# Repeated identity products on TensorE in the normalisations and the mixing, and another order in the mixing

### What does this kernel compute?

```python
x = x + _layernorm(sublayer(_layernorm(x)))
```

```python
gate_in = jnp.concatenate([hidden_states] + [stats(p) for p in paths], -1)
hmid = jax.nn.gelu(gate_in @ gate_w1.T + gate_b1, approximate=False)
logits = (hmid @ gate_w2.T + base_bias.reshape(-1)).reshape(B, L, H, P) / temp[None, None, :, None]
probs = jnp.maximum(jax.nn.softmax(logits, -1), floor_val)
probs = probs / probs.sum(-1, keepdims=True)
out = sum((probs[..., i, None] * p for i, p in enumerate(paths)))
out = out * jax.lax.rsqrt(jnp.mean(out * out, -1, keepdims=True) + 1e-05) * onorm_w
return out.reshape(B, L, -1) @ Wo.T
```

### What was edited?

`warm` multiplies the identity by itself, repeated to 512 columns, into a PSUM bank that is overwritten or not read afterwards. In a normalisation four such products follow the first group's round 1 statistics, one goes ahead of the transposes of each later group (of the last group only without router logits), and one follows the last transposes where there are no router logits. In the mixing, the first half's `hidden_x` waits for two of the path statistics, the second half's goes behind the turning of its statistics, four products follow at the end, and ScalarE takes the first half's exponentials ahead of the second half's copies.

```diff
+WARM = 4
+def warm(net, pe, bank, n):
+
+    for _ in range(n):
+        pe.matmul(bank, net.ident[:, :], net.ident[:, :].unsqueeze(1).broadcast_to([P, TB, P]), start=True, stop=True)
@@ norm_stage
             def _(pe):
+                turned, spare = (xt_ps[:, g, :].rearrange("p (t c) -> p t c", t=TB) for g in (0, B - 1))
+                pe.wait_ge(stats_ready[1].sem, stats_ready[1].at(1))
+                warm(net, pe, spare, WARM)
                 for g in range(B):
+                    if 0 < g < B - 1:
+                        warm(net, pe, spare, 1)
+                    elif g == B - 1 and not logits:
+                        pe.wait_ge(turned_act.sem, turned_act.at(1))
+                        warm(net, pe, turned, 1)
                     pe.wait_ge(normed[1].sem, normed[1].at(g + 1))
                     pe.wait_ge(normed_rest.sem, normed_rest.at(g + 1))
...
                     logits(pe, B - 1)
+                else:
+                    warm(net, pe, turned, 1)
                 if line:
                     line.tensor(pe)
@@ delta_mix_stage
             for half in range(HALVES):
                 g = 2 * half
-                for i in range(4 * half, 4 * half + 4):
-                    hidden_x(i)
+                if half == 0:
+                    pe.wait_ge(reduced.sem, reduced.at(2))
+                    for i in range(4):
+                        hidden_x(i)
                 pe.wait_ge(reduced.sem, reduced.at((half + 1) * NP))
                 turn_stats(g)
                 turn_stats(g + 1)
+                if half:
+                    for i in range(4, 8):
+                        hidden_x(i)
                 for i in range(4 * half, 4 * half + 4):
                     hidden_stats(i)
                 logits(g)
                 logits(g + 1).then_inc(gate_logits_ready.sem, 1)
+            pe.wait_ge(rms_summed.sem, rms_summed.at(1))
+            warm(net, pe, path_ps[:, 0, :].rearrange("p (t c) -> p t c", t=TB), WARM)
...
                 gelu(i)
             square(1, 2)
             square(1, 3)
+            exponentials(0)
             copy_stats(2)
             copy_stats(3)
-            exponentials(0)
             for i in range(4, 8):
                 gelu(i)
```

### What does the profiler show before the change?

How to read it: one execution, slowest core, us unless ns; L and a number is a source line. 1 busy time by engine, 2 the same in 40 slices (tenths; PEclk the granted TensorE clock), 3 DMA queues, 4 the chain that set the end, 5 groups by cost and what they waited for, 6 DMA issues and landing times. The chain is left out here.

```text
span 1588.1 us, 49016 instructions
## 1 busy us (share of the span) xinstructions
PE 1252.1 (79%) x19683; PEld 788.8 (50%) x19683; DVE 1069.9 (67%) x3488; ACT 785.8 (49%) x1377; POOL 386.5 (24%) x624
## 2 busy tenths in 40 slices
PE   4699999656999996999358999986487797469993
PEld 2144444431444444789232444454356784346993
DVE  5688887576788875335677888853464466765685
ACT  4166666650566666436422666666464455252233
POOL 3211111142111111535351111101123004016343
PEclk9599999865999997999675999997797797569997
DMA  3322221323222213021222222205122000031313
GB/s 99 114 79 78 79 80 38 129 64 120 76 80 80 82 39 117 31 80 37 85 96 93 81 84 83 79 9 34 26 99 56 3 0 2 1 135 41 90 33 90
DMA packets 81369, 108.08 MB, mean 68 GB/s; under 512 B 28922, under 2 KB 63418, under 8 KB 80032
## 3 DMA queue, kind: packets, MB, share of 16 engines
q1 hardware_dynamic: 59179, 62.02, 12.4%
q0 software_dynamic: 17744, 40.81, 9.3%
q10 hardware_dynamic: 4261, 2.72, 0.6%
HBM read 82.78 MB, written 24.71 MB: 68 GB/s over the span
## 5 line engine op out<-in xcount | busy, mean ns | idle before, releaser
L848 DVE CUSTOM_DVE_ANT_0 biased_scores<-scores_ps,bias_strip 128x512 f32<-128x512 f32 x768 | 498.6, 688 | 117.0 <-PE scores_ps L730 92.4
L821 ACT ACTIVATE probs_t<-scores_t_ps 128x1024 f32<-128x1024 f32 x384 | 392.8, 1023 | 173.4 <-PE scores_t_ps L782 173.1
L730 PE MATMUL scores_ps<-k_split,q_split 48*128 48x512 bf16 x768 | 282.8, 418 | 35.9 <-DMA q_split<-q_scr 21.1
L738 PE MATMUL scores_t_ps<-q_split,k_split 51*128 51x512 bf16 x768 | 252.1, 396 | 0.0
L801 PE MATMUL out_t_ps<-probs_t,v_head 128*32 128x128 f32 x6144 | 243.3, 274 | 0.1
L782 PE MATMUL scores_t_ps<-bias_rows,flip 96*32 96x512 bf16 (+14 forms) x3072 | 221.0, 360 | 0.0
L801 PEld LDWEIGHTS out_t_ps<-probs_t,v_head 128*32 128x32 f32 x6144 | 177.9, 110 | 49.3 <-issue 1.0
L730 PEld LDWEIGHTS scores_ps<-k_split,q_split 48*128 48x128 bf16 x768 | 67.4, 94 | 204.9 <-DVE neg_max L848 109.6
L261 POOL TENSOR_TENSOR x_res<-x_res,y_sub 128x512 f32<-128x512 f32 x32 | 40.8, 1276 | 251.3 <-ACT y_sub L236 251.3
L1033 POOL DMA_DIRECT2D bias_rows<-bias_parts_scr x48 | 33.2, 692 | 276.2 <-PE scores_t_ps L782 276.2
L782 PEld LDWEIGHTS scores_t_ps<-bias_rows,flip 96*32 96x32 bf16 x3072 | 46.6, 94 | 105.8 <-issue 105.8
(11 more groups left out here) (340 smaller groups left out, 2207.4 us busy)
## 6 DMA issues: line engine op xcount, KB each, us to landing
bias_strip<-bias_scr POOLq DMA_DIRECT2D x48, 448.0 KB, 3.8
bias_rows<-bias_parts_scr POOLq DMA_DIRECT2D x48, 186.0 KB, 5.2
slots<-in_slot_fill SPq DMA_DIRECT2D x2, 2405.0 KB, 14.2
q_split<-q_scr SPq DMA_DIRECT2D x93, 48.0 KB
k_split<-k_scr SPq DMA_DIRECT2D x90, 48.0 KB
q_scr<-parts SPq DMA_DIRECT2D x12, 256.0 KB, 2.2
k_scr<-parts SPq DMA_DIRECT2D x12, 256.0 KB, 2.8
paths<-in_fir SPq DMA_DIRECT2D x3, 1024.0 KB, 7.3
```

Source lines behind the costliest of these rows:

```text
L730: pe.matmul(s_ps[:, w, :], qs[u][rows, y * P:(y + 1) * P], ks[u][rows, y // TB * S:(y // TB + 1) * S], start=True, stop=True).then_inc(sco ...
L738: pe.matmul(st_ps[:, 2 * (g % 2) + w, :], ks[u][rows, y * P:(y + 1) * P], qs[u][rows, y // TB * S:(y // TB + 1) * S], start=True, stop=Fal ...
L821: ac.activation(probs[:, j % 2, kt, :, :], st_ps[:, 2 * (g % 2):2 * (g % 2) + 2, :], ACT.Exp, scale=-1.0).then_inc(probs_made.sem, 1)
L848: ve.tensor_tensor_reduce(out=biased[:, w, :], in0=s_ps[:, w, :], in1=reversed_row(strip[u], last), scale=1.0, scalar=3e38, op0=ALU.add, o ...
```

### How fast was the old version?

| what | value |
|---|---|
| median of three runs | 1589.32 us |
| the profiled execution, its own time | 1589.9 us |
| the profiled execution, its span in the trace | 1588.1 us |
| mean granted TensorE clock | 0.862 |
| TensorE matmuls busy | 1252.1 us (79%) |
| VectorE busy | 1069.9 us (67%) |
| ScalarE busy | 785.8 us (49%) |
| GpSimd busy | 386.5 us (24%) |

### Did it help?

The edit saved 0.95% of the run time.

| kernel | median of its runs (range) | ratio to before, 95% interval |
|---|---|---|
| before, beside it | 1588.38 us (1586.82 to 1589.69) | 1 |
| after | 1573.37 us (1570.40 to 1575.89) | 0.9905 (0.9890 to 0.9919) |

The kernel is 15.0 us faster by the medians. The profiled execution of after took 1574.08 us, with a span of 1572.3 us; before it was 1589.9 and 1588.1 us. The page of after: TensorE is 31 us busier (1283.0 against 1252.1 us), the other engines are as busy as before, and the mean granted clock went from 0.862 to 0.883. The rows give busy us, share of the span and instructions; the two groups of L120 are the repeated products of the normalisations.

What follows compares the result with a forecast made beforehand. The prediction took TensorE's idle stretches and lower clock (1.2 of 2.4 GHz) on the path as the bound. Norms 11.2 us plus mixing 1.5 us sum to 12.7 us, giving 1576.6 us; forecast 1577 us, range 1568 to 1588.

Steps and rivals of the forecast that it cites:

- The norms gain 11.2 us together: Eight norms: dense 1.4 us, quantised 2.2, delta inputs 1.2, three attention stages 2.4 together, two router norms about 2 each.
- The dense layer gains 1.4 us: Norm ahead of the dense layer: low clock costs the up product about 2.05 us; less 0.6 us, gain about 1.4.
- Each norm pays 0.6 us for products that stand ahead of the transposes: Norms: first four products end near 1084, two us after transposes once began; later groups nearly catch up; 0.6 us charged.
- The mixing gains 1.5 us, as the second half's logits still end near 1370.4 us: Mixing: exponentials no longer wait for the second half's copies (VectorE idled 7.87 us), but those logits limit the gain to 1.5.
- The four products at the mixing's end give nothing: End of the mixing, ahead of the projection: the four repeated products there were given no gain.
- The other side: Norms: clock rises too late, seven cold products delay the last transposes, over 5 us in each of eight; about 1630 us; slower 0.09.

### Why was the prediction right, and where its sum was not?

The prediction was 1577 us (1568 to 1588); 1573.4 us was measured. The main cause is the one that it named. TensorE comes out of an idle stretch at 1.2 GHz, and identity products in that stretch bring it to 2.4 GHz before the real work: in the norm ahead of the dense layer the transposes ran at a granted clock of 0.50 before, and it rose only during the first product behind them (0.76 over that product); after, both ran at 1.00. With the norms' products alone the kernel took 1577.1 us against 1588.1, 11.6 us less by the ratio of 0.9927. With the same products on 32 of the 128 rows, which left the clock at 0.50 there, it took 1651.7 us, 63.6 us more. The second cause is TensorE's new order in the mixing, to which the prediction gave no term: with it alone the kernel took 1581.0 us against 1588.9, 8.9 us less by the ratio.

- *The norms gain 11.2 us together.* Right in sum: 11.6 us (8.3 to 15.1). The shares were off, as far as single traces can tell: the experts' stages gained 6.3 us (4 predicted) and the delta layer up to its mixing 2.7 (1.2 predicted), the quantised layer 0.9 (2.2 predicted, without a working), and the three attention stages lost 0.7 us (a gain of 2.4 predicted). Stages with norms as before differ between traces by up to 2.3 us.
- *The dense layer gains 1.4 us.* In the trace it lost 0.4 us, although its first product became 2.1 us shorter. What VectorE's first sums there wait for is the load of a bias, which the stage issues when the norm is done: 18.3 us after the norm's first statistics before, 19.2 us after. It lands 29.7 and 29.3 us after that, and meanwhile TensorE stands 7.8 us before, and 9.5 after, waiting for VectorE's sums; so the shorter product wins nothing there, and the norm's later end is passed on. The 0.4 us itself is within the scatter: in three traces with the norm as before the same stretch was 0.5 to 0.8 us shorter than in the trace of before.

The timeline of VectorE, before and after:

```profile
1119.34 1.87 DVE L1296 TENSOR_TENSOR y_sub<-down_ps,y_sub 128x128 f32<-128x128 f32 x8 [30.47 <-DMA y_sub<-in_ffn_b_down]
```

```profile
1116.92 1.88 DVE L1313 TENSOR_TENSOR y_sub<-down_ps,y_sub 128x128 f32<-128x128 f32 x8 [30.19 <-DMA y_sub<-in_ffn_b_down]
```

- *Each norm pays 0.6 us for products that stand ahead of the transposes.* Right for the six norms without router logits: the last copy of the transposed tiles came 0.55 us later on average, from nothing to 1.65 us. The four products that stand first, taken as about 5.5 us, took 6.15 us ahead of the dense layer. In the two norms with router logits the last copy came 0.3 and 0.8 us earlier.
- *The mixing gains 1.5 us, as the second half's logits still end near 1370.4 us.* This is the step that failed. The mixing's change alone took 1581.0 us, 7.0 us less (4.3 to 9.5). The prediction looked at the exponentials and charged nothing for TensorE's new order, which alone gave 8.9 us (6.4 to 11.6). In the trace of that run the second half's logits are taken 6.98 us earlier. 2.85 us of it come in the first half, whose products of 32 rows run at the higher clock right behind `hidden_x`, the product of the hidden states (3.69 us instead of 7.19, less their later start). 2.68 us come as the second half's logits end 16.1 us behind the first half's instead of 18.8, now that its statistics are turned ahead of its `hidden_x`. 1.45 us come as VectorE, whose exponentials are done 5.2 us sooner, is ready when these logits end; before it came to them 1.49 us late, which is about the prediction's 1.5 us. These three parts are read from the trace; they were not timed apart. With the exponentials' move alone the kernel took 1584.7 us, 3.5 us less (1.1 to 5.9), and the new order without that move gave no less than the whole change of the mixing.
- *The four products at the mixing's end give nothing.* Right for the two kernels compared: the projection's second product takes 3.81 us in the trace of before and in that of after. The traces without those four products do not agree, though: in four of six the clock had risen when this product began, and it took 3.8 us; in two (the norms' products alone, all of them or only the first four) it rose during it, and it took 6.12 and 5.86 us. In both traces with them it took 3.81 us, but the transposes ahead of it began 0.9 and 1.6 us later than the mixing's gain alone would have had them. Their worth was not timed apart.
- *The other side: the clock does not rise, and each norm loses over 5 us.* It did not happen, but with 32 rows it did, at 6.8 to 8.5 us a norm.

The low total error, 3.6 us, is partly luck: by the traces the norms gave 8.9 us, 2.3 less than their 11.2, and the mixing 5.4 more than its 1.5.

### What carries over to other kernels?

Where TensorE has been idle and its next matmuls are on the path, compare the same instruction at both granted clocks in the trace; that difference, less the time by which filler products delay the real work, is what filler in the idle stretch can win. Before adding filler, look for real work that can be moved there: here TensorE's new order in one stage won 8.9 us without a single dummy, and sixty dummy products in eight norms won 11.6 us. Check then that the next wait is on TensorE: in the dense layer it was on a load that is issued behind the norm, and a product 2.1 us shorter won nothing there.

### What was unexpected of the hardware?

Products of 32 rows did not raise the clock. Four of them on 32 rows took 7.19 us with TensorE busy throughout, at 0.50; four on 128 rows brought the clock up within 6.15 us. In the mixing before, seven microseconds of such products ran at 0.50 to their end; where they began at the full clock, after the change, they ran their 3.70 us at it, and the logits behind them at 0.51; whether they or the logits let it fall was not tried.

The transposes of the projection raised the clock in the trace of before, in which nothing else had run on TensorE for 20 us; its timeline and granted clock:

```profile
1390.88 3.24 PEld L946 LDWEIGHTS ao_t_ps<-ident,q_tok 128*128 128x128 f32 x16 [20.57 <-issue]
```

```profile
1390.80:1395.30 4.50, 3.45 (x16) 3.24 (x16) 0.00 (x0) 3.00 (x16) 0.00 (x0) 0.64 0.00 0
```

A mean of 0.64 puts the rise 1.3 us before the end of that stretch, near 1394.0 us, while the transposes still ran (to 1394.3 us). It is not so in every execution. In the trace of the kernel with the norms' products alone, the same transposes behind as long an idle stretch, 20.5 us, ran at 0.50 to their end, and the clock rose only during the product behind them:

```profile
1382.00:1387.00 5.00, 3.65 (x16) 3.27 (x16) 0.32 (x1) 3.01 (x16) 0.00 (x0) 0.50 0.00 0
1387.00:1394.00 7.00, 6.12 (x32) 5.96 (x32) 2.69 (x4) 0.08 (x1) 0.00 (x0) 0.64 0.01 2
```

The Trainium skill, "TensorE: Matmul & The Clock Gate", Part 4, says that transposes do not count as busy time for the clock in the same way; for the fp32 transposes in the trace of before the measurement differs.
